# A graph layer and an FFN block on one core: x's products moved into the adjacency's loop, the third norm cut into batches, and finer waits at the FFN and the value tiles

## The edit

The products of x with the layer's weights leave the stretch before the loop: two of their 120 matmuls now stand behind two chunks of each of the loop's groups 1 to 60, and ScalarE scales and halves a finished tile in every sixth group, where VectorE then makes all five keys. GpSimd makes the low halves inside the loop too. x's turned tiles all have a place of their own and rotate over four PSUM banks, and the order of VectorE's work before the loop is new. The third norm is done in three batches of tiles, the first of them turned between CRO's tiles 6 and 7. DN waits for each block of 128 features by itself and writes two other PSUM banks, UP's first half waits block by block too, and the waits at the end of each feature product ahead of the value tiles (stage_clear) are gone. What is left out below are semaphore names, the moved buffers' views, and unused helpers.

```diff
-ACT_FROM = 12
+ACT_FROM = 5
+XT_BANKS = [2048, 2560, 3072, 3584]
+Y_STEP = EC // NT
+Y_EVERY = 6
+Y_READ = 8
...
-Z2_DVE = 6
+Z2_DVE = NT - 2
...
-        x_turned = [[view(OREG + 2048 * b + 1024 * i, F16, KD, TP) for i in range(2)] for b in range(2)]
+        places = [OREG, OREG + 2048, WSL + UNIT + ROW, WSL + UNIT + ROW + 2048, R1 + 51200, R1 + 56576] + [WST + 2048 * i for i in range(4)]
+        x_turned = [[view(at + 1024 * i, F16, KD, TP) for i in range(2)] for at in places]
...
                                  ALU.is_equal).then_inc(lo_ready, 1)
+        def y_read_in(g):
+            t, r = divmod(g - Y_READ, Y_EVERY)
+            return t if r == 0 and 0 <= t < NT else None
         def by_act(c):
-            return c % GC == ACT_AT and c >= GC * ACT_FROM
+            return c % GC == ACT_AT and c >= GC * ACT_FROM and y_read_in(c // GC) is None
+        def y_matmul(c):
+            g, r = divmod(c, GC)
+            q = 2 * (g - 1) + (r == 3)
+            return (q // 12, q % 12 // 3, q % 3) if r in (1, 3) and g >= 1 and q < 12 * NT else None
...
             sp.dma_start(confw[:, :], A["conf"].broadcast_to([TP, 4])).then_inc(conf_in, 16)
             sp.dma_start(dst_i, A["dst_t"]).then_inc(dst_in, 16)
+            load(LIN, A["lin_w"])
             sp.dma_start(bb[0][:, :], A["lin_b"].broadcast_to([128, D])).then_inc(linb_in, 16)
...
-            for t in range(NT):
-                pool.wait_ge(y_high, t + 1)
-                g.tensor_tensor(y_halves[:, t, 1, :], y_scaled[t % 2], y_halves[:, t, 0, :], ALU.subtract).then_inc(y_low, 1)
+            pool.sem_inc(y_low, 2 * Y_STEP)
+            pool.wait_ge(table_ready, 1)
+            edges = pool.value_load(passes[0:1, 0:1], min_val=EC, max_val=EC * ((N - 1) // WIN + 1))
+            with pool.Fori(0, edges, EC) as e0:
+                for t in range(NT):
+                    pool.wait_ge(y_high, e0 + Y_STEP * (t + 1))
+                    g.tensor_tensor(y_halves[:, t, 1, :], y_scaled[t % 2], y_halves[:, t, 0, :], ALU.subtract).then_inc(y_low, Y_STEP)
+                pool.wait_ge(y_low, e0 + (EC + 2 * Y_STEP))
+            pool.sem_inc(y_all, 1)
             pool.wait_ge(linb_in, 16)
...
+                    pe.wait_ge(xT_low, t - 3)
                 for k in range(KD):
-                    last = nc.tensor.transpose(PS[:, 2048 + 512 * (t % 2) + TP * k:2048 + 512 * (t % 2) + TP * (k + 1)],
+                    last = nc.tensor.transpose(PS[:, XT_BANKS[t % 4] + TP * k:XT_BANKS[t % 4] + TP * (k + 1)],
                                                xs[:, t, 128 * k:128 * (k + 1)], ident[0:TP, 0:TP])
                 last.then_inc(x_transposed, 1)
-            def y_product(t):
-                pe.wait_ge(xT_low, t + 1)
-                if t >= 2:
-                    pe.wait_ge(y_copied, t - 1)
-                hi, lo = x_turned[t % 2]
-                for k in range(KD):
-                    for j, (x_, w_) in enumerate(((hi, WH[0]), (hi, WL[0]), (lo, WH[0]))):
-                        last = mm_(PS[0:TP, O_BANK - 512 + 512 * (t % 2):O_BANK - 512 + 512 * (t % 2) + D], x_[:, k, :], w_[:, k, :],
-                                   start=(k == 0 and j == 0), stop=(k == KD - 1 and j == 2))
-                last.then_inc(y_done, 1)
+            def y_product(e0, t, k, j):
+                if (k, j) == (0, 0):
+                    pe.wait_ge(y_copied, e0 + Y_STEP * (t + 1))
+                x_, w_ = ((0, WH[0]), (0, WL[0]), (1, WH[0]))[j]
+                last = mm_(PS[0:TP, XT_BANKS[2 + t % 2]:XT_BANKS[2 + t % 2] + D], x_turned[t][x_][:, k, :], w_[:, k, :],
+                           start=(k == 0 and j == 0), stop=(k == KD - 1 and j == 2))
+                if (k, j) == (KD - 1, 2):
+                    last.then_inc(y_done, Y_STEP)
             mm_(DEG, zeros[:, :], iota[:, 0:NT], start=True, stop=False)
-            x_turn(0)
-            x_turn(1)
             pe.wait_ge(hi_ready, 1)
             degrees(0)
             degrees(1)
+            degrees(2)
+            for t in range(3):
+                x_turn(t)
+            degrees(3)
+            x_turn(3)
+            x_turn(4)
+            degrees(4)
+            x_turn(5)
+            x_turn(6)
+            for part in range(5, 8):
+                degrees(part)
+                x_turn(part + 2)
+            degrees(8)
+            degrees(9)
+            mm_(DEG, zeros[:, :], iota[:, 0:NT], start=False, stop=True).then_inc(deg_done, 1)
+            pe.sem_inc(hot_free, RING)
+            pe.wait_ge(xT_low, NT)
             pe.wait_ge(w_split, 1)
-            for t in range(NT):
-                y_product(t)
-                if t + 2 < NT:
-                    x_turn(t + 2)
-                if t + 2 < HOT_PARTS and t < 3:
-                    degrees(t + 2)
-                if 4 <= t < HOT_PARTS - 1:
-                    degrees(t + 1)
-            mm_(DEG, zeros[:, :], iota[:, 0:NT], start=False, stop=True).then_inc(deg_done, 1)
-            pe.sem_inc(hot_free, RING)
             pe.wait_ge(table_ready, 1)
             edges = pe.value_load(passes[0:1, 0:1], min_val=EC, max_val=EC * ((N - 1) // WIN + 1))
             with pe.Fori(0, edges, EC) as e0:
@@ -708,6 +734,8 @@
                         last = mm_(window_acc(c // GC), lo_hot[:, c, 0:TP], key_halves[:, c % RING, :, half],
                                    start=(c % GC == 0 and half == 1), stop=(c % GC == GC - 1 and half == 0))
                     last.then_inc(hot_free, 1)
+                    if y_matmul(c) is not None:
...
...
                         pe.wait_ge(accF_read, m + (f + 1))
                         for k in range(KD):
                             if unit == SPK:
+                                pe.wait_ge(zT_dve, 8 + k + 1)
                                 pe.wait_ge(keys_split, k + 1)
+                            if unit == UP0:
+                                pe.wait_ge(zT_dve, 16 + 2 * k + 2)
...
                         for u, unit in enumerate(units):
                             hi, lo = split_weights(unit)
                             for k in range(KD):
+                                pe.wait_ge(y_split, FBASE["UP0"] + KD * u + k + 1 + 2)
                                 for j, (v, w) in enumerate(((x[0], hi), (x[0], lo), (x[1], hi))):
-                                    last = mm_(PS[0:TP, b * ACC:b * ACC + D], v[:, u * KD + k, ds(i * TP, TP)], w[:, k, :],
+                                    last = mm_(PS[0:TP, O_AT + 512 * b:O_AT + 512 * b + D], v[:, u * KD + k, ds(i * TP, TP)], w[:, k, :],
                                                start=(u == 0 and k == 0 and j == 0),
                                                stop=(u == len(units) - 1 and k == KD - 1 and j == 2))
...
-            pe.wait_ge(y_low, NT)
+            pe.wait_ge(y_all, 1)
...
+            def crossed(i):
+                hi, lo = split_weights(CRO)
+                pe.wait_ge(accT_free, TBASE["CRO"] + i + 1)
+                for k in range(KD):
+                    for j, (v, w) in enumerate(((at_[0], hi), (at_[0], lo), (at_[1], hi))):
+                        last = mm_(PS[0:TP, (i % 2) * ACC:(i % 2) * ACC + D], v[:, k, TP * i:TP * (i + 1)], w[:, k, :],
+                                   start=(k == 0 and j == 0), stop=(k == KD - 1 and j == 2))
+                last.then_inc(accT_done, 1)
...
+            def turned_sums(i):
+                s, e = BATCHES[i]
+                pe.wait_ge(z2_act, min(e, Z2_DVE) + max(e - Z2_DVE - 1, 0))
+                if e > Z2_DVE:
+                    pe.wait_ge(z2_ready, 1)
                 for m in range(KD):
-                    if m >= 2:
-                        pe.wait_ge(zT_act, done_before + m - 1)
-                    for t in range(NT):
-                        at0 = (m % 2) * ACC + (t // 4) * 512 + (t % 4) * TP
-                        last = nc.tensor.transpose(PS[:, at0:at0 + TP], z[:, t, m * 128:(m + 1) * 128], ident[0:TP, 0:TP])
+                    if i:
+                        pe.wait_ge(zT_act, 12 + KD * (i - 1) + m + 1)
+                    for t in range(s, e):
+                        at0 = TURN_BANKS[m] + TP * (t - s)
+                        last = nc.tensor.transpose(PS[:, at0:at0 + TP], z2[:, t, m * 128:(m + 1) * 128], ident[0:TP, 0:TP])
                     last.then_inc(zT_done, 1)
...
-            pe.wait_ge(zT_dve, 12)
             feature_product("SPK", SPK, xn)
             feature_product("SPQ", SPQ, xn)
-            stage_clear(FB["SPO"], TB["SPV"])
             pe.wait_ge(rows_zeroed, 1)
             attention(0, False, "SPV", SPV, xn, FB["SPQ"] + 4 + 2)
             pe.wait_ge(att[0]["oT_taken"], GROUPS)
...
-            token_product("CRO", [CRO], at_)
-            pe.wait_ge(z2_ready, 1)
-            pe.wait_ge(z2_act, 1)
-            to_features(z2, 12)
-            pe.wait_ge(zT_act, 16)
-            pe.wait_ge(zT_dve, 16)
+            pe.wait_ge(w_split, CRO + 1)
+            for i in range(7):
+                crossed(i)
+            turned_sums(0)
```

(231 more changed lines are left out.)

9 lines of the change are left out of this document (1 added, 8 removed).

## The program it belongs to

```python
def gnn(x, row, col, edge_attr, lin_w, lin_b, conf_w, conf_b):
    w = sigmoid(edge_attr @ conf_w.T + conf_b)[:, 0]
    deg = zeros(N).at[row].add(1.0)
    dis = where(deg > 0, rsqrt(deg), 0)
    norm = dis[row] * dis[col] * w
    return zeros_like(x).at[col].add(x[row] * norm[:, None]) @ lin_w.T + lin_b

def block(x):
    route = softmax(gelu(x.mean(1) @ r1.T + b1) @ r2.T + b2)       # chooses one of 4 experts, twice
    so = spatial_expert(ln(x))             # 8-head attention, all keys
    to = temporal_expert(ln(x))            # 8-head attention, causal, plus its input
    x = x + cross_attention(so, to)        # 8 heads, then an output product
    return x + gelu(ln(x) @ mlp_w1.T + b1) @ mlp_w2.T + b2         # 512 -> 2048 -> 512

x = x + gnn(layernorm(x), src, dst, edge_attr, ...)
x = x + block(layernorm(x)[None])[0]
```

## The kernel as it stood

| | us |
|---|---|
| median of 3 runs | 1596.84 (1596.19 to 1597.0) |
| the profiled execution | 1596.45 |
| its span | 1594.6 |
| TensorE matmul busy | 1458.7 (91%) |
| VectorE busy | 1080.2 (68%) |
| ScalarE busy | 801.0 (50%) |
| GpSimd busy | 402.1 (25%) |
| share of the chain that ended last | TensorE 68%, VectorE 14%, issue 9%, ScalarE 4% |

### Profiler output for the unedited kernel

How to read it: one execution, slowest core, us unless ns; L and a number is a source line. 1 busy time by engine, 2 the same in 40 slices (tenths; PEclk the granted TensorE clock), 3 DMA queues, 4 the chain that set the end, 5 groups by cost and what they waited for, 6 DMA issues and landing times.

```text
span 1594.6 us, 37706 instructions
## 1 busy us (share of the span) xinstructions
PE 1458.7 (91%) x15322; PEld 889.4 (56%) x15322; DVE 1080.2 (68%) x1612; ACT 801.0 (50%) x1099; POOL 402.1 (25%) x233
## 2 busy tenths in 40 slices
PE   3978899699999999899999989999999997699898
PEld 3756657454556556554555655446566554455565
DVE  6699965565989887453777849569889875555100
ACT  4369833222877878312576751247878880321000
POOL 2030031250121212540011243501211226585000
PEclk9989999799999999999999999999999998799999
DMA  4000041220000000110000000310000002301000
GB/s 123 1 1 2 2 117 58 79 80 1 2 2 2 2 2 2 50 64 1 1 3 2 2 28 27 91 34 2 2 2 2 2 2 78 92 27 53 13 26 26
DMA packets 12668, 44.20 MB, mean 28 GB/s; under 512 B 3740, under 2 KB 3990, under 8 KB 9205
## 3 DMA queue, kind: packets, MB, share of 16 engines
q1 hardware_dynamic: 11207, 39.47, 8.3%
q10 hardware_dynamic: 1308, 2.56, 0.7%
HBM read 34.35 MB, written 7.68 MB: 26 GB/s over the span
## 4 chain that ended last, share of the span: by engine, by line
PE 68%; DVE 14%; issue 9%; ACT 4%; PEld 2%; DMA 1%; POOL 1%; DVEq 1%; ACTq 0%; SPq 0%; POOLq 0%
PE PS L727 20%; PE PS L760 8%; PE PS L853 8%; PE PS L870 7%; PE PS L742 5%; DVE arena L1434 4%; PE PS L929 4%; PE PS L772 4%; DVE arena L1579 3%; PE PS L933 3%; PE PS L931 3%; ACT arena L1183 2%; PE PS L855 2%; DVE arena L1569 1%; POOL arena L572 1%
## 5 line engine op out<-in xcount | busy, mean ns | idle before, releaser
L1579 DVE TENSOR_REDUCE arena<-PS 128x2 f32<-128x1024 f32 (+7 forms) x316 | 313.2, 998 | 32.5 <-PE PS L870 25.2
L727 PE MATMUL PS<-arena 128*128 128x512 f16 (+1 forms) x1728 | 315.5, 345 | 20.6 <-DVE arena L1540 9.2
L1174 ACT ACTIVATE arena<-PS 128x1024 f32<-128x1024 f32 (+4 forms) x324 | 266.7, 823 | 113.0 <-PE PS L855 82.3
L572 POOL TENSOR_TENSOR arena<-arena 128x708 f16<-128x708 f32 (+9 forms) x81 | 136.6, 1686 | 682.2 <-ACT arena L1183 682.2
L1569 DVE TENSOR_TENSOR arena<-arena 128x708 f16<-128x708 f32 (+7 forms) x243 | 239.7, 987 | 61.4 <-ACT arena L1183 58.8
L1183 ACT ACTIVATE arena<-arena 128x1024 f16<-128x1024 f32 (+4 forms) x324 | 275.4, 851 | 0.0
L727 PEld LDWEIGHTS PS<-arena 128*128 x1728 | 170.3, 99 | 165.4 <-issue 30.9
L929 PEld LDWEIGHTS PS<-arena 128*128 128x128 f16 (+1 forms) x2040 | 183.3, 97 | 122.1 <-issue 90.6
L929 PE MATMUL PS<-arena 128*128 128x65 f16 (+1 forms) x2040 | 220.7, 195 | 24.9 <-DVE arena L1614 13.8
L853 PE MATMUL PS<-arena 64*128 64x354 f16 (+8 forms) x1944 | 218.4, 330 | 2.3 <-ACT arena L1191 2.1
L931 PE MATMUL PS<-arena 128*128 128x64 f16 (+1 forms) x2040 | 218.3, 192 | 0.0
(11 more groups left out here) (216 smaller groups left out, 1638.8 us busy)
## 6 DMA issues: line engine op xcount, KB each, us to landing
arena<-x_spill SPq DMA_DIRECT2D x2, 2240.0 KB
arena<-in_tm_w SPq DMA_DIRECT2D x4, 1024.0 KB, 4.8
arena<-in_up_w SPq DMA_DIRECT2D x4, 1024.0 KB, 4.9
arena<-in_dn_w SPq DMA_DIRECT2D x4, 1024.0 KB, 4.9
x_spill<-arena SPq DMA_DIRECT2D x4, 896.0 KB
arena<-in_cr_w SPq DMA_DIRECT2D x3, 1024.0 KB, 4.8
out<-arena SPq DMA_DIRECT2D x10, 250.0 KB
arena<-in_x ACTq DMA_DIRECT2D x2, 1120.0 KB
```

Source lines behind the costliest of these rows:

```text
L727: last = mm_(PS[:, b * ACC + s:b * ACC + e], w[:, k, ds(m * 128, 128)], v[:, k, s:e], start=(k == 0 and i == 0), stop=(k == KD - 1 and i = ...
L1174: a_(e32[u % 3][0:rows_, :, 0:e - s], PS[0:rows_, at:at + 1024].rearrange("p (h c) -> p h c", h=2)[:, :, 0:e - s], ACT.Exp).then_inc(S["ex ...
L1579: v.tensor_reduce(part_max[g % 2][0:rows_, :, t - CHUNKS[c][0], r], PS[0:rows_, at0:at0 + 1024].rearrange("p (h c) -> p h c", h=2)[:, :, 0 ...
```

## Forecast, written ahead of the run

It saw VectorE's waits before the loop, the loop itself and TensorE's idle seams as what counts. Terms -18 + 8 - 4 - 4.4 - 4.5 = -23 us gave 1574 us, range 1563 to 1588, chance 0.93 faster by over 0.2%.

## On the chip

The edit saved 1.4% of the run time.

The changed kernel takes 1573.32 us (median of 4 runs, 1572.28 to 1574.43), against 1596.51 us before: by the runs a ratio of 0.9859, 95% interval 0.9842 to 0.9876. The forecast was 1574 us. The profiled execution took 1572.61 us, its span 1570.8 us.

The account below looks back on a forecast made before the run.

Parts of the forecast that it names:

- Products in the loop: Adjacency's loop: x's products return at 0.24 us each, partly beyond TensorE's waits, and VectorE gets more keys; 8 us lost.
- VectorE's extra keys: In the loop: ScalarE makes keys in three groups fewer, which adds about 2 us to VectorE.
- The 6 us: In the loop: the part of x's products expected to stick out beyond TensorE's 18.0 us of waits; at most 10.8 us.
- The front, up to the loop's first key: Before the loop: nearly all 19.3 us of VectorE's idle time returns, less ten low parts and ten hot tables; about 18 us gained.
- The forecast's slower case: All 28.8 us of products add to the loop, front gives only 12 us, norm nothing; 1607 us; slower, chance 0.04.
- The value stages: Seams at the value tiles: three stages no longer wait for ScalarE's read; 4.5 us gained in all.
- The third norm: Between crossed products and FFN, 23.07 us: batches put two thirds of the norm under the products; estimated gain 4 us.
- The FFN: FFN's second half no longer waits 4.4 us for the last split; 4.4 us gained.

## Review

### Why the prediction was right, and which of its steps were off

**The main cause of the 23 us.** It has two parts of about the same size. With everything ahead of the adjacency's product put back as it was, and only the waits changed from the first feature product on (the third norm in batches, finer waits at the FFN and the value tiles), the kernel took 1584.76 us: 11.9 us come from these waits, and the other 11.4 us from the stretch ahead of the adjacency's loop and the loop itself. In the trace the loop's first key comes 12.46 us earlier (70.75 against 83.21 us), and the loop with the adjacency's preparation takes 0.87 us longer, although it now holds 120 products of 512 columns. Of what the stretch ahead gave, no run parts the products' leaving from the new order of VectorE's work; in the trace VectorE's wait for turned tiles, which stood behind the products, fell by 10.5 us, and its wait for x, which the new order fills, by 5.9 us.

**Products in the loop: +8 us forecast, +0.87 us measured.** The forecast set the products' 28.8 us against the 18.0 us that TensorE was recorded as waiting there, and let 6 us stick out, and 2 us for VectorE's extra keys. The 6 us failed: VectorE sets every group (four keys and a window in 1.54 us with the products, 1.55 without), and with 100 of the 120 products left out the stretch from the first key to the adjacency's first product stayed as long, 119.87 us against 119.06, while TensorE's wait for keys rose from 6.1 to 15.4 us. The records of small matmuls overlap (the 660 of the loop before, of 283 ns each, add up to 187 us and lie in 94.4 us of busy time), so their busy time is no measure of what TensorE has left. The forecast named that reason and took off too little. The 0.87 us are about what three more keys cost VectorE, an estimate from groups of five and of four keys in the kernel before (1.85 and 1.55 us): 0.3 us each.

**The front, up to the loop's first key: -18 us forecast, -12.46 us measured.** The forecast expected nearly all of VectorE's 19.3 us of waiting for turned tiles and for x back, and took VectorE's own operations to last as long as before. The idle time came back nearly as forecast: those two waits fell to 2.9 us, and all of VectorE's idle time ahead of the first key fell by 17.1 us (29.7 us before, 12.7 us after). What failed is the other half: VectorE is busy 58.1 us there and not 53.5. GpSimd's split of the first weight ran from 15.6 us on in the kernel before, beside x's statistics; it now comes at 42.5 us and holds up two VectorE operations. A subtraction of edge values takes 2.08 us and not 0.50 beside the split's first operation, and a hot table takes 6.07 us and not 2.31 beside its second, of 4.18 us. With that split left out both took their usual time again, the first key came 5.4 us earlier, and the kernel took 1569.49 us. The Trainium skill, page "SBUF — State Buffer", section "SBUF: two separate sides", says that a VectorE operation with two SBUF inputs and a GpSimd operation that reads SBUF share a port pair by an exclusive lock, and the later one blocks. The trace agrees: the table began 0.31 us behind GpSimd and ended 2.2 us after it, which is nearly the 2.31 us that a table takes elsewhere. The forecast's slower case had named this split, as a hold on the late turns that leaves the front 12 us; its sum had nothing for it.

More could be had in the idle time that is left. In its last 5.15 us VectorE waits for TensorE's degree matmuls (6.06 us in the kernel before), and without x's products between them these ran at about half the rate: 33 in 3.6 us, where they had taken 2.02 us. With 36 dense matmuls added to TensorE's program they took 2.04 to 2.09 us, four turns of x took 0.59 and not 1.07 us, and the first key came 4.0 us earlier in spite of the added work. The Trainium skill, page "TensorE: Matmul & The Clock Gate", section "What's actually happening", has this as the default: "the default state is throttled, and activity releases the throttle." The trace agrees with the first half by these rates, which are a factor of 1.8 apart; as to the second half, 20.2 us of degree matmuls and turns without a gap (51.0 to 71.2 us) did not raise the rate here, and the added dense matmuls did. With both edits, the split left out and the dense matmuls added, the first key came at 64.31 us, less early than the two gains together, because the added matmuls take 4.4 us of TensorE's own time there.

So the front and the loop together gave 11.6 us where 10 were forecast: two steps missed, the loop's by 7 us to the good and the front's by 5.5 us to the bad.

**The value stages: -4.5 us forecast, -2.9 us measured.** The forecast took the three waits of 1.5 us for ScalarE's read at the value tiles as won, and they are gone. A wait of 1.4 us came in their place, which it did not have: TensorE's first products behind the value tiles wait for VectorE's last split of the queries or keys. It stands in the third stage (1.37 us ahead of 1015.02 us), where by the trace GpSimd holds VectorE up: the high half of that split took 4.61 us from 1003.67 us, beside a GpSimd operation of 4.07 us, and 0.81 us at 340.21 us, in the first stage. No run leaves that GpSimd operation out.

**The third norm: -4 us forecast, -1.25 us measured.** The stretch that the forecast put at 23.07 us is 23.10 us by its own two figures. The forecast saw that ScalarE reads two batches in series. It did not see that the first batch's low parts, now between the crossed tiles, would meet GpSimd's split of an FFN weight: 2.25 and 4.28 us for operations of 0.68 and 0.42 us, and a wait of 3.16 us for TensorE, behind which 12 matmuls took 4.31 us and not 2.80 (granted clock 0.57 from 1340 to 1344 us). With these low parts behind the ninth tile the stretch took 48.39 us and not 50.63, and the kernel 1570.44 us. What is left of the stretch is mostly the 16 us from ScalarE's first tile of the second batch to the first FFN product, which that move did not change.

**The FFN: -4.4 us forecast, -7.95 us measured.** The wait of 4.4 us ahead of the second half is gone, as forecast. The step that was too small is what the wait did to the clock: before, TensorE idled 4.4 us and ran the next 5 us at a granted clock of 0.51, with 12 matmuls in them; now it does not idle and runs 24 in 5 us at 1.00. That is 2.6 us more (DN in 103.61 and not 106.20 us); with only the waits from the first feature product on changed, DN took 103.61 us as well. The last 1.0 us is in the first half (103.73 against 104.73 us), which varied between 103.7 and 105.3 us in the changed kernel and those made from it by edits elsewhere, so it is not told apart.

The total of 1574 us came within 1 us by luck: misses of 7.1 us (loop) and 3.6 us (FFN) to the good and of 5.5 us (front), 2.8 us (norm) and 1.6 us (value stages) to the bad cancel. The signs and the places were right; the sizes of the front, the loop, the value stages, the norm and the FFN were not.

### What to carry to other kernels

Work moved into a loop can be nearly free while another engine sets the loop's pace; read that pace from that engine's period (here 1.55 us before and 1.54 after), not from the busy time of the engine that takes the work. When work is taken out of a stretch, look at what it kept up there: here, without x's products, TensorE's small matmuls ran at about half the rate. When the order changes, look at what now stands side by side: here a GpSimd split came beside a VectorE table and cost it 3.8 us. An idle gap ahead of a long product can cost itself and the slow matmuls behind it (here 4.4 and 2.6 us).

### What was not expected of the hardware

- From 50.95 to 71.2 us TensorE ran degree matmuls of 10 columns and some turns without a gap, and the degree matmuls stayed at 104 ns each (33 in 3.42 us, by the chain's starts), against 61 ns before (2.02 us). The granted clock reads 1.00 over that stretch, as it does from the start of the span. That the lower level (1.2 GHz) stood there is read from the rates alone, of the degree matmuls and of the turns, and no row of the clock shows it.
- GpSimd beside VectorE also held up tiny operations: with the third norm's first low parts moved behind the ninth crossed tile, the second batch's scale, an operation of 4 columns, took 1.98 us beside GpSimd's split of a weight, where it takes 0.17 us alone.
